# Graph convolution with layer norm: more rounding buffers, a longer lead and four row buffers in the second pass

**Profile.** How to read it: one execution, slowest core, us unless ns; L and a number is a source line. 1 busy time by engine, 2 the same in 40 slices (tenths; PEclk the granted TensorE clock), 3 DMA queues, 4 the chain that set the end, 5 groups by cost and what they waited for, 6 DMA issues and landing times. The chain is left out here.

```text
span 1022.7 us, 8679 instructions
## 1 busy us (share of the span) xinstructions
PE 838.8 (82%) x3072; PEld 555.1 (54%) x3072; DVE 766.1 (75%) x618; ACT 433.7 (42%) x511; POOL 76.8 (8%) x38
## 2 busy tenths in 40 slices
PE   0125394887999999898989999999999888888886
PEld 0112142343444445566666767787887666666664
DVE  5895976748364366979796979786888778888875
ACT  0000000000000113645555566665768777777774
POOL 0000000000000001010101010101010221222110
PEclk9977696989999999999999999999999999999998
DMA  8999999999999989989988988898999989999920
GB/s 365 421 422 421 421 421 421 393 371 404 383 419 422 422 326 377 365 340 366 361 318 320 379 316 340 335 383 345 377 369 387 364 328 353 345 348 352 347 94 21
DMA packets 58218, 364.63 MB, mean 357 GB/s; under 512 B 6464, under 2 KB 6848, under 8 KB 16064
## 3 DMA queue, kind: packets, MB, share of 16 engines
q1 hardware_dynamic: 49824, 349.26, 86.7%
q10 hardware_dynamic: 8352, 14.81, 3.9%
HBM read 356.71 MB, written 7.34 MB: 356 GB/s over the span
## 5 line engine op out<-in xcount | busy, mean ns | idle before, releaser
L429 DVE TENSOR_TENSOR tile_lo<-tile,tile_hi 128x2048 fp32r<-128x2048 f32 x169 | 383.9, 2288 | 79.7 <-ACT tile_hi L563 79.4
L563 ACT ACTIVATE tile_hi<-tile 128x2048 fp32r<-128x2048 f32 x169 | 319.1, 1912 | 119.0 <-PE acc L726 80.6
L726 PE MATMUL acc<-tile_lo,factors 128*128 128x512 f32 x676 | 272.3, 403 | 46.5 <-DVE tile_lo L429 46.3
L720 PE MATMUL acc<-tile_hi,factors 128*128 128x512 f32 x704 | 280.8, 399 | 1.7 <-DVE factors L421 1.7
L722 PE MATMUL acc<-tile_hi,factors 128*128 128x512 f32 x704 | 274.8, 390 | 0.0
L708 PE MATMUL acc<-tile,scaled 128*128 128x512 f32 x456 | 207.2, 607 | 43.1 <-DMA tile<-adj_t 43.1
L378 DVE TENSOR_TENSOR sums<-sums,tile 128x2048 f32<-128x2048 f32 x86 | 197.0, 2291 | 12.3 <-DMA tile<-adj_t 10.7
L726 PEld LDWEIGHTS acc<-tile_lo,factors 128*128 128x128 f32 x676 | 126.7, 187 | 102.5 <-DVE tile_lo L429 77.8
L708 PEld LDWEIGHTS acc<-tile,scaled 128*128 128x128 f32 x456 | 87.1, 195 | 148.1 <-issue 102.4
L720 PEld LDWEIGHTS acc<-tile_hi,factors 128*128 128x128 f32 x704 | 132.3, 188 | 30.7 <-DVE factors L421 5.2
L722 PEld LDWEIGHTS acc<-tile_hi,factors 128*128 128x128 f32 x704 | 132.3, 188 | 29.2 <-issue 1.7
(11 more groups left out here) (50 smaller groups left out, 352.8 us busy)
## 6 DMA issues: line engine op xcount, KB each, us to landing
tile<-adj_t SPq DMA_DIRECT2D x299, 1024.0 KB, 7.1
tile_by_factors<-adj_t SPq DMA_DIRECT2D x21, 1024.0 KB, 14.9
tile_by_hi<-adj_t SPq DMA_DIRECT2D x9, 1024.0 KB, 13.1
xt_in<-x_t SPq DMA_DIRECT2D x16, 256.0 KB, 11.5
sums<-x ACTq DMA_DIRECT2D x16, 256.0 KB, 6.3
out<-sums ACTq DMA_DIRECT2D x16, 256.0 KB, 6.5
xt_in<-parked ACTq DMA_DIRECT2D x12, 256.0 KB, 6.3
parked<-whole_t ACTq DMA_DIRECT2D x6, 256.0 KB, 7.5
```

The lines of the kernel that those rows point to most:

```text
L429: nc.vector.tensor_tensor(tile_lo[slot_of[t, j]][:, :], tile(t, j), tile_hi[n % HI][:, :].bitcast(f32), ALU.subtract).then_inc(lo_ready, 1)
L563: nc.scalar.activation(tile_hi[n % HI][:, :], tile(t, j), ACT.Copy).then_inc(hi_ready, 1)
L720: nc.tensor.matmul(bank, lo, tile_hi[n % HI][:, columns], start=(first and k == 0), stop=False, skip_group_check=again)
L726: mm = nc.tensor.matmul(bank, hi, tile_lo[slot][:, columns], start=False, stop=(last and k == KB - 1), skip_group_check=again)
```

**Old kernel.**

| | before |
|---|---|
| time, median of 3 runs | 1024.67 us (1023.43 to 1028.29) |
| profiled execution | 1024.46 us, span 1022.7 us |
| TensorE matmul busy | 838.8 us (82%) |
| VectorE busy | 766.1 us (75%) |
| ScalarE busy | 433.7 us (42%) |
| GpSimd busy | 76.8 us (8%) |
| DMA | 364.63 MB, mean 357 GB/s |

**Task.**

```python
deg = jnp.sum(adj, axis=1)
d = deg ** (-0.5)
d = jnp.where(jnp.isinf(d), 0.0, d)
adj_norm = d[:, None] * adj * d[None, :]
out = adj_norm @ (x @ weight) + bias
x = layernorm(x + out, axis=-1)        # no scale or shift, eps 1e-5
```

**Change tried.** Only for the second pass: two more `tile_hi` buffers, five in all, which take the place of the last two of the 13 tile buffers (until the second pass begins those two places still take tiles, though none that are only summed); rounding and remainder are issued three products ahead instead of one; z, x, their sums and their semaphores have four buffers instead of two, the two new ones in places of the scaled features that are no longer used; and the layer norm steps of a row lie in rounds 1, 3, 4, 6, 8, 10, 12 after its last product, where they were in 1, 2, 3, 5, 7, 8, 9.

```diff
-    AHEAD = 1
+    AHEAD, AHEAD_SECOND = 1, 3
+    ROWS = 4
+    MORE_HI = 2
...
-                if n < first_ahead:
-                    got.append(("fetch", t, j))
-                else:
-                    if n == first_ahead:
-                        got += [("fetch", *p) for p in products[n:n + AHEAD]]
-                    got += [("fetch", *p) for p in products[n + AHEAD:n + AHEAD + 1]]
+                ahead = 0 if n < first_ahead else AHEAD if n < first_second else AHEAD_SECOND
+                for p in products[len(fetched):n + ahead + 1]:
+                    fetched.append(p)
+                    got.append(("fetch", *p))
...
+    HI_SLOTS = list(range(HI)) + list(range(HI + OWN - MORE_HI, HI + OWN))
+    hi_of, hi_before, in_turn = [], [], list(range(HI))
+    for n, p in enumerate(split):
+        if p == second[0]:
+            in_turn = list(range(HI, HI + MORE_HI)) + in_turn
+        b = in_turn.pop(0)
+        in_turn.append(b)
+        hi_before.append(max((m for m in range(n) if hi_of[m] == b), default=None))
+        hi_of.append(b)
...
-                and (after[0] == "product" or HI <= s < HI + OWN)]
+                and (after[0] == "product" or s not in HI_SLOTS and s < HI + OWN)]
...
-    WHOLE, TURN_BACK, RESIDUAL, SQUARES, VARIANCE, SHIFT, STORE = 1, 2, 3, 5, 7, 8, 9
+    WHOLE, TURN_BACK, RESIDUAL, SQUARES, VARIANCE, SHIFT, STORE = 1, 3, 4, 6, 8, 10, 12
...
-        for s in range(OWN):
+        for s in range(OWN - MORE_HI):
             sb(f"own{s}", [P, CELLS])
+        tile_hi += [sb(f"tile_hi{b}", [P, CELLS], f32r) for b in range(HI, HI + MORE_HI)]
...
+        z = [rows_in_sums[:, 0], rows_in_sums[:, 1], scaled[:, 2, 0], scaled[:, 3, 0]]
+        x_in = [rows_in_sums[:, 2], rows_in_sums[:, 3], scaled[:, 2, 1], scaled[:, 3, 1]]
...
-                if e >= 2:
-                    dve.wait_ge(y_stored[b], 16 * (e // 2))
-                    dve.wait_ge(variance_ready, e - 1)
+                if e >= ROWS:
+                    dve.wait_ge(y_stored[b], 16 * (e // ROWS))
+                    dve.wait_ge(variance_ready, e - ROWS + 1)
...
-                if n >= HI:
-                    wait_product(act, *split[n - HI])
-                elif n in lent_to:
-                    act.wait_ge(multiplied, lent_to[n])
-                nc.scalar.activation(tile_hi[n % HI][:, :], tile(t, j), ACT.Copy).then_inc(hi_ready, 1)
+                if hi_before[n] is not None:
+                    wait_product(act, *split[hi_before[n]])
+                elif HI_SLOTS[hi_of[n]] in lent_to:
+                    act.wait_ge(multiplied, lent_to[HI_SLOTS[hi_of[n]]])
+                nc.scalar.activation(tile_hi[hi_of[n]][:, :], tile(t, j), ACT.Copy).then_inc(hi_ready, 1)
```

More of the change, by code:

```diff
@@ L106, in normalized_adjacency_layernorm @@
     first_ahead = product_no[split[0]]
+    first_second = product_no[second[0]]
+    fetched = []
     def with_fetches(items):
@@ L149, in normalized_adjacency_layernorm @@
     SLOTS = HI + OWN + LENT
+    HI_SLOTS = list(range(HI)) + list(range(HI + OWN - MORE_HI, HI + OWN))
[7 more added lines that the diff above has]
+        hi_of.append(b)
     def lent_until(slot):
-        if slot < HI:
-            return place["fetch", split[slot][0], split[slot][1]]
+        if slot in HI_SLOTS:
+            t, j = split[hi_of.index(HI_SLOTS.index(slot))]
+            return place["fetch", t, j]
         if slot >= HI + OWN:
@@ L243, in normalized_adjacency_layernorm @@
         bias_sum = sb("bias_sum", [P, 1])
[L244 to L248, removed]
+        z_sum = sb("z_sum", [P, ROWS, KB])
+        square_sum = sb("square_sum", [P, ROWS, KB])
+        variance = sb("variance", [P, ROWS, KB])
+        rstd = sb("rstd", [P, ROWS, KB])
+        shift = sb("shift", [P, ROWS, KB])
         minus_mean = total
-        z = sums[:, 0:2 * TILE].rearrange("p (b i c) -> p b i c", b=2, c=C)
-        x_in = sums[:, 2 * TILE:4 * TILE].rearrange("p (b i c) -> p b i c", b=2, c=C)
+        rows_in_sums = sums[:, :].rearrange("p (b i c) -> p b i c", b=4, c=C)
+        z = [rows_in_sums[:, 0], rows_in_sums[:, 1], scaled[:, 2, 0], scaled[:, 3, 0]]
+        x_in = [rows_in_sums[:, 2], rows_in_sums[:, 3], scaled[:, 2, 1], scaled[:, 3, 1]]
         ident = folded[:, 0:C]
@@ L268, in normalized_adjacency_layernorm @@
         xt_loaded = sem("xt_loaded")
-        x_loaded = [sem(f"x_loaded{b}") for b in range(2)]
-        y_stored = [sem(f"y_stored{b}") for b in range(2)]
+        x_loaded = [sem(f"x_loaded{b}") for b in range(ROWS)]
+        y_stored = [sem(f"y_stored{b}") for b in range(ROWS)]
         park_stored = [sem(f"park_stored{b}") for b in range(2)]
@@ L428, in rest_of_tile @@
                 wait_loaded(dve, (t, j))
-                nc.vector.tensor_tensor(tile_lo[slot_of[t, j]][:, :], tile(t, j), tile_hi[n % HI][:, :].bitcast(f32),
+                nc.vector.tensor_tensor(tile_lo[slot_of[t, j]][:, :], tile(t, j), tile_hi[hi_of[n]][:, :].bitcast(f32),
                                         ALU.subtract).then_inc(lo_ready, 1)
@@ L443, in residual @@
             def residual(e):
-                b, r = e % 2, row_of(FIRST_DONE + e)
+                b, r = e % ROWS, row_of(FIRST_DONE + e)
                 dve.wait_ge(bias_loaded, 32)
-                dve.wait_ge(x_loaded[b], 16 * (e // 2 + 1))
-                nc.vector.tensor_tensor(x_in[:, b], x_in[:, b], bias_in[:, None, :].to_broadcast([P, KB, C]),
+                dve.wait_ge(x_loaded[b], 16 * (e // ROWS + 1))
+                nc.vector.tensor_tensor(x_in[b][:, :, :], x_in[b][:, :, :], bias_in[:, None, :].to_broadcast([P, KB, C]),
                                         ALU.add).then_inc(xb_ready, 1)
@@ L451, in residual @@
                 dve.wait_ge(xb_ready, e + 1)
-                if e >= 2:
-                    dve.wait_ge(y_stored[b], 16 * (e // 2))
-                    dve.wait_ge(variance_ready, e - 1)
+                if e >= ROWS:
+                    dve.wait_ge(y_stored[b], 16 * (e // ROWS))
+                    dve.wait_ge(variance_ready, e - ROWS + 1)
                 for k in range(KB):
-                    nc.vector.scalar_tensor_tensor(z[:, b, k, 1:C], turned[:, k, 1:C], d[:, r, k:k + 1],
-                                                   x_in[:, b, k, 1:C], ALU.mult, ALU.add,
+                    nc.vector.scalar_tensor_tensor(z[b][:, k, 1:C], turned[:, k, 1:C], d[:, r, k:k + 1],
+                                                   x_in[b][:, k, 1:C], ALU.mult, ALU.add,
                                                    accum_out=z_sum[:, b, k:k + 1]).then_inc(z_ready, 1)
                 dve.wait_ge(z_ready, KB * (e + 1))
-                nc.vector.scalar_tensor_tensor(z[:, b, :, 0], minus_mean[:, r, :], -float(C), z_sum[:, b, :],
+                nc.vector.scalar_tensor_tensor(z[b][:, :, 0], minus_mean[:, r, :], -float(C), z_sum[:, b, :],
                                                ALU.mult, ALU.subtract).then_inc(z_first, 1)
             def deviation(e):
-                b = e % 2
+                b = e % ROWS
                 dve.wait_ge(squared, KB * (e + 1))
@@ L519, in _ @@
                 pool.wait_ge(variance_ready, e + 1)
-                nc.gpsimd.tensor_tensor(rstd[:, e % 2, :], variance[:, e % 2, :], minus_half[:, :], ALU.pow
+                nc.gpsimd.tensor_tensor(rstd[:, e % ROWS, :], variance[:, e % ROWS, :], minus_half[:, :], ALU.pow
                                         ).then_inc(rstd_ready, 1)
@@ L588, in load_rows @@
             def load_rows(e):
-                act.dma_start(x_in[:, e % 2], rows_of[row_of(FIRST_DONE + e)]).then_inc(x_loaded[e % 2], 16)
+                act.dma_start(x_in[e % ROWS][:, :, :], rows_of[row_of(FIRST_DONE + e)]).then_inc(x_loaded[e % ROWS], 16)
             def load_parked(t):
@@ L616, in squares_of @@
                 for k in range(KB):
-                    nc.scalar.activation(x_in[:, b, k, :], z[:, b, k, :], ACT.Square,
+                    nc.scalar.activation(x_in[b][:, k, :], z[b][:, k, :], ACT.Square,
                                          bias=minus_mean[:, r, k:k + 1],
                                          accum_out=square_sum[:, b, k:k + 1]).then_inc(squared, 1)
-                if e + 2 < NT:
+                if e + ROWS < NT:
                     act.wait_ge(squared, KB * (e + 1))
-                    load_rows(e + 2)
+                    load_rows(e + ROWS)
             def store(e):
-                b = e % 2
+                b = e % ROWS
                 act.wait_ge(squared, KB * (e + 1))
@@ L629, in store @@
                 for k in range(KB):
-                    nc.scalar.activation(z[:, b, k, :], z[:, b, k, :], ACT.Identity,
+                    nc.scalar.activation(z[b][:, k, :], z[b][:, k, :], ACT.Identity,
                                          bias=shift[:, b, k:k + 1], scale=rstd[:, b, k:k + 1]
@@ L633, in store @@
                 act.wait_ge(y_ready, KB * (e + 1))
```

(13 more changed lines are left out.)

**Outcome.** Run time went down by 2.9%.

The changed kernel takes 994.6 us (992.47 to 995.99) against 1024.05 us (1022.36 to 1028.29) for the kernel before on the same chip: ratio 0.9705, 95% interval 0.9682 to 0.9729, 29.5 us less. The profiled execution has a span of 992.7 us.

What follows compares the result with a forecast made beforehand. The prediction took TensorE's waits in the second pass as the bound, 27.5 us plus some 3 us, with VectorE nearly as tight. About 60% of 30 us back, 18 us, gave 1007 us, range 998 to 1019.

Steps and rivals of the forecast that it cites:

- The step that failed: Second pass: one product of lead lets layer norm steps starve TensorE, which waited 27.5 us for remainders; three products help.
- the ring of waits: Second pass, 260 us: TensorE waited 27.5 us for remainders, VectorE 28.0 for roundings, ScalarE 35.1 for products freeing buffers.
- about 60% of 30 us: Second pass: the expected share of TensorE's waits won back, 18 us.
- the bound: Second pass: gain limited by TensorE's 27.5 us of waits, plus some 3 us estimated for the pass's last part.
- The reason given for 60%: Second pass: VectorE, busy 41.9 of 50 us, bounds nearly as tightly as TensorE; both won't reach 100%.
- The 3.33 us for a product: Second pass: time per product, from 260 us over 78 products, expected to fall to 3.1 us.
- The row buffers' 3.8 us: Second pass: waits for stored rows, 3.8 us, which four row buffers take away.
- The DMA: Second pass: share already 0.95 and two tile buffers fewer, but loads some ten tiles ahead should only just be caught up.
- The rival, full queues and 1026 us: Second pass: eleven tile buffers make loads wait for products, about 1026 us; no own chance (same 0.10, slower 0.05).
- the share of 0.95: Second pass, a 50 us stretch: DMA share already 0.95, named as a point against the change.
- The end: After the last product: transposes, layer norm and store of the last row stay about as long.

**Why the direction was right and the cause wrong.**

- **The main cause** of the 29.5 us is where two steps of a finished row's layer norm, VectorE's shift and ScalarE's store, stand among the rounds (a round is the part of the engines' programs that goes with one product), with four row buffers to make room for it. In the kernel before, variance, shift and store stood in neighbouring rounds (7, 8, 9), so VectorE waited for GpSimd's power, which lies between variance and shift (11.7 us from 720 to 980 us), ScalarE for VectorE's shift (19.7 us), and the next rounding stood behind the store on ScalarE. Row buffers alone gave 1020.5 us; with them and only shift and store moved from rounds 8 and 9 to 9 and 11 the kernel took 991.1 us: the whole gain (ratio 0.9663 to the kernel before on its chip, where the whole change has 0.9705).
- **Its two parts.** With shift in round 9 and the store in round 13, apart from each other but the store in one round with another row's squares, it took 1004.5 us. So of the 29.4 us between 1020.5 and 991.1, 16.0 came with the store clear of the wait for the shift, and 13.4 with squares and store in separate rounds of ScalarE; the other order was not run. What VectorE's own wait for GpSimd is worth beside ScalarE's wait for the shift no run separates. With four row buffers and the steps up to the variance one round later, VectorE waited 4.5 us for GpSimd between 790 and 970 us instead of 11.7, and the kernel took 1025.6 us, 5 us more than with the row buffers alone. That speaks for a small worth; why it took more is not shown.
- **The step that failed** is the prediction's cause: "with one product of lead, whenever a layer norm step occupies VectorE or ScalarE, TensorE runs dry", and so three products of lead and two more buffers give the time back. It read the ring of waits rightly (TensorE for the remainder, VectorE for the rounding, ScalarE for the product), but took the length of the lead for its weak point. With the lead back at one product, and all else as changed, the kernel took 993.0 us; with lead and buffers but old rounds and rows, 1028.6 us. The new rounds, which carry the gain, had no term in the sum, and neither had the two waits of 11.7 and 19.7 us that they end. That the change was faster at all is owed to this part that was not priced: the direction was right by luck.
- **The size was wrong** in the term "about 60% of 30 us": the 29.5 us are nearly all of the 30 us that it took for the bound. TensorE's wait for remainders fell from 46.3 to 17.7 us over the whole run, 28.6 us. That fall alone is no gain: with only the old rounds put back it fell as far, to 17.9 us, and the kernel took 1027.1 us, as TensorE waited elsewhere. The reason given for 60%, that two nearly full engines won't both get full, did not hold: from 850 to 900 us TensorE is busy 49.6 and VectorE 47.9 of 50 us. So the time, 994.6 us, lies below the range of 998 to 1019. The 3.33 us for a product took in the end of the first pass: from 790 to 970 us, inside the second, there were 52 roundings before and 62 after, one in 3.5 and one in 2.9 us.
- **The row buffers' 3.8 us** (VectorE's waits for stored rows) was right as their direct effect (alone they gave 4.0 us). Their larger part was missed: the new rounds with two row buffers took 1048.5 us, because the residual of a row then meets the store of the row two before it and waits for it, 50.3 us in all.
- **The DMA** was no limit, as forecast: from 745 to 990 us no engine waited for a tile, before or after. The rival, full queues and 1026 us, did not come; the share of 0.95 at 349 GB/s was no sign of a limit, as the same engines moved 419 GB/s in the changed kernel.
- **The end** kept its length, as forecast: from the last row's first VectorE step to the end of the span it was 10.25 us (1012.45 to 1022.7) and is 10.23 us (982.47 to 992.7).
- **What the lead does by itself** is a cost. With old rounds and four row buffers in both, five rounding buffers and a lead of three took 1027.1 us against 1020.5 (ratios 1.002 and 0.9962). Between 790 and 970 us TensorE's wait for remainders, 22.9 us with the row buffers alone, was gone, but it waited 22.6 us for the copy that it turns back, and its granted clock from 800 to 850 us was 0.93 instead of 1.00; how the 6.6 us divide was not separated. At the passage into the second pass the degree sums of the last row also stand behind four remainders instead of two. TensorE waits 3.6 us for them in the changed kernel and is busy 45.2 of 50 us there (750 to 800), at a granted clock of 0.93; with the lead alone put back it is busy 48.3 us at 1.00.

**What to carry to other kernels.**

When engines that run in program order share a pipeline with small side steps, look for side steps whose producer stands just before them on another engine, and move the consumer a round or two later before making the main pipeline deeper; here two round numbers and two more row buffers did what a longer lead could not. Also count how many side steps of one engine fall into one round when several rows are under way, since their period decides which ones coincide. More distance keeps buffers longer, so it needs buffers for the rows under way: the same new rounds with two row buffers instead of four lost 23 us (1048.5 against 1025.5).

**What was not expected of the hardware.**

- GpSimd's power of 128 x 4 values took 2.98 us when one of VectorE's remainders had begun before it, and 1.01 us with VectorE idle or when the power itself began first, by 0.27 us; the remainder behind it still took 2.29 us. GpSimd is busy 8% of the span, yet in one row of the kernel before (at 884 us) its power held VectorE's shift up 0.90 us past the remainder, and ScalarE's store waited 1.53 us for that shift.
- TensorE's granted clock read 0.50 (1.2 of 2.4 GHz) from 768 to 772 us in the changed kernel, after a wait of 3.6 us, and was 1.00 before it and from 774 us on. In those 4 us it did 10 matmuls, from 778 to 782 us 19, so this wait cost more than its own length.
- The DMA engines' busy share rose from 0.95 to 1.02 while their rate rose from 349 to 419 GB/s. In this profile the share does not tell how much rate is left.
